# A loop of five turns written out as a straight program in a two-layer transformer kernel

### Which function is being tuned?

```
x = x + 0.5 * ffn0(norm(x))      # low-rank feed-forward, gelu
x = x + attn0(norm(x))           # 16 causal softmax heads of 8, an inner norm
x = x + 0.5 * ffn0(norm(x))
x = x + 0.5 * moe(norm(x))       # shared branch plus 8 experts, top 2
x = x + attn1(norm(x))           # 16 causal heads, exp by a 2nd-order Taylor series
x = x + 0.5 * moe(norm(x))
```

### Which lines change?

The loop of the program is replaced by a loop of the language that writes the program, so that the body is laid down five times, one behind the other, with `i` a plain number from 0 to 4. The steps, their order on each engine and the waits are the same. The wait values are constants, and the addresses of the loads and stores too. The register instructions and the branch of line 560 fall away on all five engines.

```diff
         def run(eng, fns, engine):
 
             steps(fns, 0, "begin", engine)
-            with eng.Fori(0, TURNS) as i:
+            for i in range(TURNS):
                 steps(fns, i, "body", engine)
             steps(fns, 0, "finish", engine)
```

### Where does the old version spend its time?

One profiled execution on the slowest core, in us unless ns is written; L12 is line 12 of the kernel. 1 busy time (PEld: TensorE's weight loads), 2 busy tenths in 40 slices (PEclk: granted clock), 3 DMA queues, 4 the chain that ended last, 5 costly groups with the idle time before them and its releaser, 6 DMA issues. The chain is left out here.

```text
span 1525.3 us, 30378 instructions
## 1 busy us (share of the span) xinstructions
PE 1249.5 (82%) x10040; PEld 687.8 (45%) x10064; DVE 1078.3 (71%) x3235; ACT 757.7 (50%) x1251; POOL 307.8 (20%) x807
## 2 busy tenths in 40 slices
PE   5598659888798877888789887888778889898886
PEld 3254235445443454435454344543445335554544
DVE  6985378667786678856788657876687667776756
ACT  3166336652566435664266532765327663454442
POOL 1024001430014200242002420123101331022220
PEclk8799779998899988999889997999979999999999
DMA  3100000000010000100001000010000100101000
GB/s 114 42 2 1 7 21 22 23 8 22 10 37 7 8 26 6 43 2 11 27 2 43 8 10 21 2 43 8 17 13 1 43 1 2 43 8 43 1 2 14
DMA packets 37243, 29.20 MB, mean 19 GB/s; under 512 B 7960, under 2 KB 36304, under 8 KB 37072
## 3 DMA queue, kind: packets, MB, share of 16 engines
q1 hardware_dynamic: 37072, 27.04, 6.6%
HBM read 5.90 MB, written 2.10 MB: 5 GB/s over the span
## 5 line engine op out<-in xcount | busy, mean ns | idle before, releaser
L772 ACT ACTIVATE left<-bank 128x512 f32<-128x512 f32 x280 | 160.6, 601 | 86.3 <-PE bank L1242 83.8
L814 ACT ACTIVATE right<-bank 128x512 f32<-128x512 f32 x280 | 158.6, 602 | 88.5 <-PE bank L1329 81.5
L962 DVE TENSOR_REDUCE left<-bank 128x4 f32<-128x512 f32 x280 | 184.5, 682 | 22.0 <-PE bank L1223 21.0
L1221 PE MATMUL bank<-left 128*128 128x512 f16 (+1 forms) x448 | 130.2, 341 | 67.0 <-DVE left L952 29.9
L1165 PE MATMUL bank<-right,pairs 128*128 128x512 f16 x588 | 167.9, 410 | 20.1 <-DVE right L1041 11.9
L1092 DVE TENSOR_SCALAR right<-right 128x1024 f32<-128x1024 f32 x168 | 105.7, 655 | 64.9 <-ACT right L814 63.7
L1062 DVE SCALAR_TENSOR_TENSOR right<-bank,right 128x128 f32<-128x128 f32 x448 | 125.9, 343 | 30.2 <-PE bank L1305 26.1
L1355 PE MATMUL bank<-right 128*32 128x256 f32 (+3 forms) x1792 | 133.1, 435 | 0.0
L1305 PE MATMUL bank<-ew,right 128*128 128x128 f32 x896 | 119.7, 278 | 10.0 <-ACT right L791 5.7
L1305 PEld LDWEIGHTS bank<-ew,right 128*128 128x128 f32 x896 | 113.4, 191 | 30.5 <-ACT right L791 11.2
L1242 PE MATMUL bank<-left 128*128 128x512 f16 (+1 forms) x448 | 102.4, 304 | 16.8 <-DMA left<-left 8.9
(11 more groups left out here) (281 smaller groups left out, 2289.8 us busy)
## 6 DMA issues: line engine op xcount, KB each, us to landing
right<-right SPq DMA_DIRECT2D x168, 64.0 KB, 2.1
left<-left SPq DMA_DIRECT2D x168, 32.0 KB, 1.9
left<-x_dram SPq DMA_DIRECT2D x7, 256.0 KB, 2.8
out_dram<-right SPq DMA_DIRECT2D x7, 256.0 KB, 2.5
left<-left SPq DMA_DIRECT2D x24, 64.0 KB, 2.1
right<-right SPq DMA_DIRECT2D x24, 32.0 KB, 1.9
wo<-wo_dram SPq DMA_DIRECT2D x1, 512.0 KB, 3.5
ew<-ew_dram SPq DMA_DIRECT2D x1, 512.0 KB, 4.2
```

The source lines that it names most:

```text
L772: act.activation(h.probs[:, g % 2, u * S:(u + 1) * S], ps[:, :], ACT.Exp).then_inc(h.act, 1)
L814: act.activation(h.wts[:, p % 2, u * S:(u + 1) * S], ps[:, :], ACT.Square, bias=1.0, scale=FEAT ** -0.5).then_inc(h.act, 1)
L962: dve.tensor_reduce(h.bmax[:, u * NT:(u + 1) * NT], ps[:, :].rearrange("p (b k) -> p b k", k=P), AX.X, ALU.max).then_inc(h.dve, 1)
L1221: mm(ps[:, c0:c0 + n_keys], h.q0a[:, g, qt * P:(qt + 1) * P], h.kpad0[:, g * GH + j, 0:n_keys], start=True, stop=False)
```

### How fast was the old version?

| | |
|---|---|
| median of 3 runs | 1528.44 us (1524.53 to 1531.28) |
| profiled execution | 1527.06 us |
| its span, first to last instruction | 1525.3 us |
| mean granted PE clock | 0.937 |
| PE, DVE, ACT, POOL busy | 82%, 71%, 50%, 20% |
| instructions in the span | 30378 |
| first L1005 of each turn, and of the finish | 203.60, 388.11, 572.71, 758.07, 944.64, 1128.30 us |

### What was expected?

No engine is full, so hand-offs where all engines stand still set the end. Stops at turn ends (-8.9) and waits (-0.7) give -9.6 us, 1527.06 to 1517.5 us; the stated range is 1510 to 1527, the forecast's own 1512 to 1521.

### What happened to the run time?

Run time went down by 0.81%.

The straight program takes 1516.45 us (median of 8 runs, 1510.05 to 1520.85), the loop on the same chip 1527.62 (8 runs, 1524.53 to 1531.28). The ratio is 0.9919, interval 0.9900 to 0.9938: 11.2 us in the medians, 0.8% by the ratio, and a saving of between 9.5 and 15.3 us. The forecast was 1517.5.

What follows compares the result with a forecast made beforehand.

Steps and rivals of the forecast that it cites:

- -8.9: DVE's idle time before copy L1005 at four turn ends, about 2.2 us each, all to go: 8.9 us saved.
- -0.7: Net of changed helpers at two-wait starts: POOL's masks +0.5, PE's transposes -1.2, a gate's pair on DVE nothing.
- The stop: At taken branches of line 560 DVE ends last, so its whole 8.9 us of gaps goes; PE's scores finish before.
- the clock as a rival: PE's granted clock falls, every turn like the fourth, losing 6.2 us: 1523.7 us; chance 0.11.
- The rival of the stop that stays: Turn-end stop is the price of fetching the next instructions, only the branch goes: 1526.1 us; chance 0.11.
- The registers: Register instructions ahead of turn-dependent waits, 26.7 us on PE from line 569, run ahead of queued work: counted at nothing.
- The rival with all 26.7 us of them on the path: All of line 569's register arithmetic on PE was on the path: 1490.8 us; chance 0.05.
- The waits: Helpers at two-wait starts: POOL's masks 0.065 us later, second waits on DVE and PE 0.09 sooner; together -0.7 us.
- POOL pays more: All 180 mask groups on POOL start later on the path, +11.7 us: 1529.9 us; chance 0.06.
- the starved stream: New instruction blocks stop PE 2.48 us each, seven making it slower by over 0.5%, ten giving 1542; chance 0.08.
- The copies of successive turns: Sign of being right: the copies of successive turns lie about 2.2 us closer than 184.5 to 186.5.

Runs made afterwards that it cites:

- hold in the same place: Straight program with DVE held by eight unused statistics at the start of turns 2 to 5: 1523.73 us, 0.9957 to the loop kernel.
- DVE's loop alone: Loop kept on DVE only, the other four engines straight with constants: 1526.49 us, 0.9988 to the loop kernel.
- straight with registers: Straight program with the turn number in a register of each engine, so no branches but register arithmetic kept: 1525.47 us, 0.9967 to the loop kernel.
- hints: Loop kernel with a hint ahead of each branch that it will be taken: 1526.50 us, 0.9980 to the loop kernel.
- straight kernel's second trace: Trace from running the unaltered straight program again, the slowest of its six runs at 1522.08 us; median 1517.44 us, 0.9912 to the loop kernel.
- registers on PE alone: Straight program with the turn number in a register on PE only: 1523.02 us, 0.9949 to the loop kernel.
- registers on DVE alone: Straight program with the turn number in a register on DVE only: 1518.38 us, 0.9918 to the loop kernel.
- Turning the waits back: Straight program with the two waits exchanged in six places of POOL and DVE and two of PE: 1512.05 us, 0.9868 to the loop kernel.

### Why was the prediction right, and where it was not?

The time was right, in part by luck. Of the two terms in the sum, -8.9 and -0.7, the first is right as to what happens and about right in size, and the second is a small net of two larger effects; a cost that I set at nothing was there. Nor do the parts simply add: 8.9 us of stops and the 7 to 8 of the registers below would be 16, where 11.2 were measured. What the stop is worth depends on what else the program has.

*The stop.* That it goes, and that DVE is last at the turn end, is as predicted: L1005 behind L1062, PE's first scores done before. A hold in the same place costs its length (5.8 to 6.9 us for 6.2), and DVE's loop alone costs 10.7 us for 8.2 of stops, so 8.9 us of stops in the straight program would cost about 8.9. But taken out of a program that keeps its registers, the stops gave 5 us (straight with registers) or 3 (hints). The hinted trace shows half of a gap lost in a gate that came under the half clock. I had weighed the clock as a rival for the whole change, to take 6.2 us. It did not take that, but it is at work with constants too: in the straight kernel's second trace all four gates start some 0.9 us late under the half clock, and that run took 1522.08 us; in the first trace one of four does, and that run took 1510.05. So the clock alone does not tell why the stop was worth less with registers, and that stays open.

*The rival of the stop that stays* is out: L1005 has no idle time ahead of it in the straight program, and with the hint a taken branch has none either. The rule in the Trainium skill, page "Advanced Engine Details and Errata", section "Control Flow Timing", with some 108 ns for a compare-and-branch, fits DVE's 63 and 68 ns as to order and, with the block announced, is about a third of PE's 352; for the 3353 ns of the unannounced one the trace decides.

*The registers* were the step that failed. I counted them at nothing, since the releasers named for L1005 and L1221 were the only ones called "issue". From straight with registers to straight there are 0.9967 - 0.9912 to 0.9919, that is 7 to 8 us. With registers on PE alone 5.6 us were there, with registers on DVE alone nothing that can be told from nothing; ACT and POOL alone were not run. No trace shows PE starved: with registers it has no new idle time called "issue". What is seen is that the register instruction, as the helper, makes the first of two waits pay 0.08 us more, and the rows of "issue" don't show this, since such a start counts as released by ACT or DVE. But those delays add up to 2 us at most on PE. The clock is lower too, 0.9285 and 0.9305 for 0.9365 and 0.9385 with constants; by the estimate of 0.6 us for 0.001 that would go with some 5 of PE's 5.6 us and with 4 to 5 of the 7 to 8. So that the registers cost time is shown, and how is not. The rival with all 26.7 us of them on the path was too large by a factor of over three.

*The waits.* Direction and size of each were right: POOL from 0.07 to 0.14, the pair of a gate closer, its second multiplication 0.72 us behind the first, and no more idle time of PE behind POOL. But I took only seven masks as on the path, from PE's idle time. Turning the waits back gave 5.4 us. In the traces POOL's starts come some 11 us sooner in all over the whole program, DVE's 5 and PE's matmuls under 1, of which 6, 3 and under 1 fall in the five turns: by these numbers and the ratios (0.9868 for 0.9912) between a third and a half of such delays is on the path. So constants bring two things against each other, a gain at first waits and a loss at second ones. My -0.7 stood for a loss of 3 to 5 us in the five turns (an estimate from the 5.4) and, if the net is the 7 to 8 above, a gain of 10 to 13; that gain is worked out and was not measured by itself.

*POOL pays more* and *the starved stream* did not come: PE's stretches behind POOL and at L1180 stand as they were the earlier trace rows. The prediction worked out 54 packets of q8 for the five turns, leaving out the second queue, q14; the straight program took 51 on q8 there and the loop 63, and no stop came with them.

*The copies of successive turns* were to lie 2.2 us closer. They lie 3.6 closer in the trace of the shortest of eight runs and 2.4 closer in the second trace, so the sign came about and the excess is not shown to be the change's.

### What carries over to other kernels?

Read the end of a loop in order of time over all engines: a stop at the branch costs its length if the last engine has it and less on another (10.7 us for DVE's 8.2, 4.0 for PE's 11.1 of idle time), and a prefetch or a straight program takes it away. Where an instruction has two waits, put the one that ends last on the instruction itself; which that is depends on whether the other's helper is a register instruction or a bare semaphore, so it has to be looked up again after a change from registers to constants. Idle time of a PE that is not last at the place can still cost, by the half clock that follows; before trusting a gain of two microseconds, see which matmuls will then lie under it. And read more than one trace of a kernel before taking a difference for the change's: two of the straight kernel differ by 12 us.

### What did the runs show of the hardware?

The straight program fetches fewer instructions than the loop. The queues before and after:

```profile
q8 instruction: 93, 1.52, 0.4%
q14 instruction: 78, 0.64, 0.1%
```

```profile
q8 instruction: 80, 1.31, 0.4%
q14 instruction: 53, 0.43, 0.1%
```

The loop of one body took 13 and 25 packets more than five bodies one behind the other. Part of this is the register instructions: straight with registers took 84 and 67. Against that the loop still took 9 and 11 more, so laying down one body saved no fetching, and it must have been brought in anew each turn. The Trainium skill, page "Advanced Engine Details and Errata", section "ISA Cache", gives an engine 32 KB for instructions (TensorE 128 KB) in lines of 16 KB, which are 256 instructions, and counts two lines. Two lines would hold 512 instructions and 128 KB would hold 2048, both estimates from the page's figures; PE has 1257 matmuls and 1260 weight loads in a turn, which by either can't stay there. The packets agree, at 1.31 MB / 80 = 16.4 KB each on q8; the lines themselves no run here shows. And a hint that costs 36 ns on PE removes 3 us of its stop.

ACT loads five tables less in a straight program (1251 to 1246 instructions, 7.0 us of its busy time), and the hinted loop still has all 1251. I had not foreseen it. ACT idles 10 us at that place of a turn, so it should not weigh, but no run tried it alone.

What decides between 3 to 5 us for the stop with registers and 6 for a hold of 6.2 with constants is not settled, nor is how much of the 5.6 us of PE's registers goes through the lower clock (0.9285 for 0.9365), and what lowers it.
